# Layer 3's output projection: the gate multiplied into the weight once, and its tiles added to x from PSUM

## The chip, the cores and the metric

The kernel runs on one core of a Trainium2 chip. The metric is the device time in microseconds (us) of one execution; shown for the kernel before are the median and the extremes of three runs. One more execution was profiled, and all rows below come from it.

## The reference, cut to what matters

Four batch elements of x (1024 tokens by 128 features) pass four layers. Each layer adds to x a gated attention part and then a gated feed-forward part. The change is in the attention part of layer 3:

```python
h = _layernorm(x) * (1 + ca) + sa
x = x + ga * _L3_attn_ref(h, ...)
# in _L3_attn_ref: a delta-rule recurrence over the tokens gives o, and then
o = o.swapaxes(0, 1) * gate          # sigmoid gate, one value a token and channel
return o @ Wo.T + bo
```

`ga` is one row of 128 numbers for each element, worked out at the start from that element's conditioning vector. Since it only scales the columns of the result, ga * (o Wo + bo) is the same as o (Wo ga) + bo ga.

## The kernel before, in words

Each element has its own stretch of SBUF (`arena`, a `Room`) and its own two PSUM banks; x of an element is 8 tiles of 128 tokens (`r.x[:, t, :]`). For every stage and engine there is a generator that yields after each step (`l3_pe`, `l3_act`, `l3_dve`, `l3_pool`), and `element_pe` and its like string the stages together, so that each engine has four streams of steps, one for each element, and a fifth for common work. The order in which an engine takes a step from one of the five is written out by hand: `TURNS` has a string of digits for each engine, a digit for a step, and `play` follows it. Engines work through their own order strictly; what crosses engines is a semaphore for each engine and element, raised by `up` and waited for by `wait_ge`. All transfers are issued by SyncE.

Layer 3's attention takes the tokens in two groups g of four tiles. A group is normalised, projected, and a 128 by 128 triangular matrix is inverted for each tile (`inv_pe`, `inv_act`, `inv_dve`, `inv_pool`). After the inversion (stage mark `l3i`) each tile t goes through a chain between TensorE and VectorE: `e3c`, `e3u`, `e3r` (the recurrent state R), `e3ut`, `e3s` (scores), `e3o` (output), `e3p` (projection by Wo). GpSimd makes `qg`. In this kernel the end of a tile is:

```python
pe.mm(ps[:, 0:128], m.oT, wsm("wo3"))                  # e3p
dve.tt(m.sc, ps[:, 0:128], row("bo3"), ALU.add)        # e3wo, waits for e3p
pool.tt(m.sc, m.sc, r.row(2), ALU.mult)                # waits for e3wo and the gate row
pool.tt(r.x[:, t, :], r.x[:, t, :], m.sc, ALU.add)     # e3out
```

`m.sc` also holds the scores, so the next tile's `e3sc` on VectorE waits for `e3out` of this one. `r.row(2)` is the gate row, spread over all partitions by a transfer. After the last tile, the feed-forward part (`l3f_*`, marks `f3`) starts with VectorE's statistics of all 8 tiles (`features_dve`), which wait until all engines have left the attention (`enter(dve, b, "l3")`). Its expert weights are fetched by a transfer once the router's index is known. The helpers that record operations are lines 87 (matmul), 90 (transpose), 98 and 99 (activation), 104 (`tt`), 107 (`ts`), 110 (`stt`), 113 (copy) and 130 and 133 (statistics); the profile names these lines.

Of the kernel before, what the change touches and what calls it, by code (L numbers as in the profile page):

```python
# [338 lines left out]
class Delta:  # L339


    def __init__(self, room, l):
# [15 lines left out]
        else:  # L358
            self.hT, self.DT, self.grow = self.a, r.take(512), r.take(512)
            self.S, self.R = r.take(128), r.take(128)  # L360
            cc = r.take(44)
# [19 lines left out]
class Ffn3:  # L381
    def __init__(self, room):
# [9 lines left out]
    "pe": ("2000000000000120002230001222000112200011100211012003013211003031110332001332322330320113213131222121"  # L392
          "1333222011133020000112103211133320042330100300213103322000203332002200300100003001200100032022202021"
          "0011000230032021022113112213312210002232011011312222110311031101122101101011221210112122011311311221"
          "0112113100332221123221101131122112123003312233332031003302003000130332210100120030003320030211033011"
          "1002000223300123203320230310002133000330220330030011120001200221011020300313304001233023110313322112"
          "3111032001003220001222001222011121001211000220222001302220130011320011212212213332121220200333031201"
          "0323123122111331331300323122301233213103313232311102132122121213001122331111300211333303223021233311"
          "0223101333003230320000023113310331332032200223321100022320123300313330023103322231003321033300030113"
          "3002231122020021023211303332200131301130201332122311311302220312110320112111100213221000122213301322"  # L400
          "1310300300113210221100301221133022223132321110310320220113320000012211023221133113230113000132022313"
          "2221312112232110010031133030323133112211303112012222211031023111332022333312002330200202302211331313"
          "1330210302321223100222200230011332033311230220030200330110111303010223332203310033211000202002301201"
          "1110032001100011033102301100300111211200012200221310001112001111230221001222112200333110221003111003"
          "3200022001312032221003122331231120332332011222302221203210012013220121122121213100122013333121331122"
          "0111130233223123200331233312001121223022022203133122113203310013223231212202232123001233221233000331"
          "3102211120331230033133233031032310100301303110333113313221323012301330221003333121330010122310302330"
          "1100221003003320330122022230200130011200210021101132030022012000220220023021213002110302022200023332"
          "0211111322030120022232211322110112323113233311223131222111221101202110023132211021101322121200223110"
          "1231322333202213332321311132321121213311222133223322030220012000230300033303003300030320010310000110"  # L410
          "3001110011000333110333110133201011100100110131031110331001330001322332210032002221112333011231303222"
          "0011022002220030032211132311003033231113002330332223321103302302121212202011122201221123112221221131"
          "2112110132333011232022223301112233203023020030200122231222330130020013301301322200333300233222300231"
          "3303312203110030303330113323302332011300330213120023300110333020300303130303331133223232313332200132"
          "2010012210122103112211221112211221102322233122022331100112002120111300213302100110003300023033200123"
          "2320023333011022311311300003300133300033302230032220033332201333130011211001310300311113321131221133"
          "2232213231221033122100112200122111122211210221200221332221113331023132211311010330312213033023302332"
          "2323033131102312332233213332311221303331303003103311031332323012313330231132022332202000220120011100"
          "2310302303112033300330011003033300233103120011000222010002210210331103033001011031201101100310311201"
          "1020113310130212121110033221323230321022103320133110233221231233012210231200213112013322103033122312"  # L420
          "3021313122213312331230021322021233233202302211320032111320321402310230223210023002302312320130033103"
          "2322230212120011003011322100121103311003331132230320201122012102443311022311220120012110221313313231"
          "1322103321223032213301330220013130213302213032213243013231323301131002310233122301301423012311203323"
          "0122321322331234313231223232000020230232331113111031333120002121120221332023311133231010322033320002"
          "220333312232322223333133000110211"),
    "dve": ("4000000000000000440111424242222222001122222230011133303233401000031221110020200113121003111000422202"
           "3300133330211001112000003131211321300000121111032000033233321212230033331142102122000030030032330120"
           "0000100011133232223231112110000101102113222000000333330112121320113333210123331221213311101110324211"
           "3322111102220222210122333300222220333001222311333000333222333230022333212211223220020111112110013332"
           "1023021333123333313210112211011101212012111212230000310112001120001211330000020100001100111011020000"  # L430
           "1132331111011110300002300030000000223000130001001100112000300311002302011332013000200130030000222222"
           "2211122222222200000003132000000212110000002232111130031311110023210302212211300100333100233321020322"
           "0320301022121112332132031031233120000022220100101220001020122213111222233321113122231122233331203032"
           "1111001102322220023333031133031331321202103023002333310210001001113232310012122131313222102111022332"
           "3131133111333132323220032100020333333211110332000003333003300032202332332302111110331220033202220133"
           "3311203032213003003331311122200211110033110010333300033130013222220003122220002113333112310221222211"
           "0000102122220311333221121133333220010012332332123331111120322233311112103102002021330102131112020332"
           "3101000313131210021322221310332203103112021123210123023131220031200013010121102320212112320133311102"
           "0223022231110232211333122211123010331133313323000001003222321121131112211320002023002330003133310002"
           "2113300122223330032222233300003033111203322110301011301122222332002002211310111333331001122130130222"  # L440
           "0003311133011000300330111122300020110222322113302003100233003212222110200000011110000001331330202111"
           "0012220110210120020113002111201110222210100121112222000200112110022311023331033333011220000100012013"
           "2133333223312033010333222032231122311333322223221122232122011101222220232110031100000111222111132203"
           "2000003331000130033213112112223131013213322210212110013233222333220030022223330220233311022311112221"
           "1133232220130022311221302211131113333110003103301310033311122232232332311100033300033133003311211123"
           "3032133301100321333112230033311122022022200223133331132230003030332012001000200222211103001222002203"
           "3232033101000033212111002020020110332030002211212200012000022332122030030311321321103332302202330210"
           "2020212123100212120123023232312231311123231121233131112212223111212122311132221113002331111200202223"
           "0002010112202231311120011311203330000003321333322200200000003322022200113311100223001220121101111100"
           "0100000000013110010033321233111111102001003021111311202310321000103330333111211111111111113223330222"  # L450
           "2222220023212311112222122022212231022233311113331000332222222222322212133322321300003020000003323222"
           "2133302231332322320021110233333333333001223330013111313310030111132300333333330003333333333233333313"
           "3322323311333333230031333003312222222323223333001120310000332311111330210120031011120110322033120223"
# [2676 lines left out]
```

## Time and profile before

| what | us |
|---|---|
| median of three runs | 1737.48 |
| lowest and highest run | 1735.43 and 1738.29 |
| span of the profiled execution (first to last instruction) | 1734.0 |
| TensorE matmul busy | 1698.0 (98%) |
| TensorE weight load busy | 1300.6 (75%) |
| VectorE busy | 1234.6 (71%) |
| GpSimd busy | 1218.5 (70%) |
| ScalarE busy | 1088.9 (63%) |

Of the profiled execution nothing but the span is recorded as its time; the span is 3.5 us below the median of the three timed runs, and differences between the two kernels are read as differences of the same kind of time. Matmuls are pipelined and their ends are modelled, so that the busy share of TensorE says less than the distance between the starts of its instructions. PE is TensorE's matmuls, PEld its weight loads, DVE is VectorE, ACT ScalarE, POOL GpSimd. An fp32 matmul of the program shows as two instructions of PE, a transpose as one.

### The profile page before, as it was taken

To read this page: it belongs to the slowest core of one execution; us is meant where nothing else is said; L and a number is where in the kernel's file an instruction comes from. 1 tells how busy PE (TensorE), PEld (TensorE's weight loads), DVE (VectorE), ACT (ScalarE), POOL (GpSimd) and SP (SyncE) were. 2 spreads that over 40 slices of the span, in tenths; PEclk is the share of its full clock that TensorE was granted. 3 is DMA by queue.
4 is the path that set the end of the run, shared out by engine and by line. 5 is a ranking of instruction groups with operands and counts; after the bars stand their busy time and mean duration, and the time that the engine had idled before them with its cause. 6 is when DMAs were issued, how large, how long until landed. Compare 5 with 4: busy or idle time off the path is not lost.

```text
span 1734.0 us, 31744 instructions
## 1 busy us (share of the span) xinstructions
PE 1698.0 (98%) x10006; PEld 1300.6 (75%) x10006; DVE 1234.6 (71%) x4490; ACT 1088.9 (63%) x2904; POOL 1218.5 (70%) x1771
## 2 busy tenths in 40 slices
PE   8999999999999999999999999999999899999998
PEld 5788888876667676676666677767788787788976
DVE  7864335688987988988899866445566766578773
ACT  6555226556677678777776786446546666665656
POOL 5655649898878987888789785135347876666667
PEclk9999999999999999999999999999999999999999
DMA  7100000010000000000000000000000001000002
GB/s 254 71 29 1 1 2 3 3 51 1 1 1 1 1 1 1 1 1 1 1 1 1 1 11 6 1 1 7 2 3 3 1 18 31 21 1 2 2 2 73
DMA packets 24027, 26.70 MB, mean 15 GB/s; under 512 B 3492, under 2 KB 20772, under 8 KB 23476
## 3 DMA queue, kind: packets, MB, share of 16 engines
q1 hardware_dynamic: 23860, 24.67, 4.4%
q8 instruction: 81, 1.33, 0.3%
q14 instruction: 86, 0.70, 0.1%
HBM read 22.52 MB, written 2.15 MB: 14 GB/s over the span
## 4 chain that ended last, share of the span: by engine, by line
PE 80%; POOL 6%; DVE 6%; ACT 4%; issue 2%; DMA 0%; SPq 0%; POOLq 0%; ACTq 0%; DVEq 0%
PE ps L87 74%; PE ps L90 7%; POOL arena L104 6%; ACT arena L98 4%; DVE arena L104 2%; DVE arena L110 1%; DVE arena L130 1%; DVE arena L147 1%; ACT arena L99 0%; DVE arena L133 0%; ACT L98 0%; DVE arena L107 0%; DMA arena<-in_x 0%; DVE arena L136 0%; DVE ps L147 0%
## 5 line engine op out<-in xcount | busy, mean ns | idle before, releaser
L104 POOL TENSOR_TENSOR arena<-arena 128x512 f32<-128x512 f32 (+6 forms) x836 | 715.5, 869 | 278.4 <-DVE arena L110 96.9
L98 ACT ACTIVATE arena<-ps 128x128 f32<-128x128 f32 (+11 forms) x1204 | 338.6, 326 | 394.1 <-PE ps L87 287.8
L87 PE MATMUL ps<-arena 128*128 128x128 f32 (+4 forms) x2792 | 441.0, 291 | 10.0 <-DVE arena L104 3.5
L87 PEld LDWEIGHTS ps<-arena 128*128 128x128 f32 x2792 | 373.3, 191 | 97.9 <-issue 46.5
L104 DVE TENSOR_TENSOR arena<-ps,arena 128x128 f32<-128x128 f32 (+4 forms) x696 | 312.9, 468 | 176.0 <-PE ps L87 163.6
L98 ACT ACTIVATE arena<-arena 128x128 f32<-128x128 f32 (+1 forms) x836 | 321.2, 439 | 51.3 <-POOL arena L104 39.6
L87 PE MATMUL ps<-arena,moe 128*128 128x256 f32 (+1 forms) x960 | 288.2, 439 | 0.0
L87 PE MATMUL ps<-arena,cst 128*128 128x504 f32 (+2 forms) x768 | 283.6, 489 | 2.2 <-ACT arena L98 1.1
L98 ACT ACTIVATE arena<-ps,cols 128x512 f32<-128x512 f32 x324 | 216.8, 688 | 103.3 <-PE ps L87 96.5
L104 POOL TENSOR_TENSOR arena<-arena,cst 128x144 f32<-128x144 f32 (+7 forms) x536 | 186.2, 356 | 93.0 <-ACT arena L98 57.4
L110 DVE SCALAR_TENSOR_TENSOR arena<-ps,arena 128x128 f32<-128x128 f32 (+1 forms) x476 | 156.6, 364 | 120.4 <-PE ps L87 94.2
L90 PE MATMUL ps<-cst,arena 128*128 128x128 f32 (+1 forms) x1296 | 231.4, 274 | 6.9 <-ACT arena L98 4.0
L87 PEld LDWEIGHTS ps<-moe,arena 128*128 128x128 f32 x1728 | 202.1, 192 | 21.7 <-issue 14.9
L104 POOL TENSOR_TENSOR arena<-arena,mhalf 128x4 f32<-128x4 f32 (+1 forms) x140 | 150.2, 1073 | 93.0 <-DVE arena L147 89.2
L87 PEld LDWEIGHTS ps<-arena,moe 128*128 128x128 f32 x960 | 172.3, 190 | 51.2 <-issue 25.0
L90 PEld LDWEIGHTS ps<-cst,arena 128*128 128x128 f32 (+1 forms) x1296 | 157.7, 142 | 64.8 <-issue 24.6
L87 PE MATMUL ps<-moe,arena 128*128 128x128 f32 x1728 | 204.8, 275 | 0.0
L147 DVE TENSOR_REDUCE arena<-arena 128x4 f32<-128x8 f32 (+3 forms) x368 | 180.1, 519 | 17.2 <-POOL arena L104 9.6
L87 PEld LDWEIGHTS ps<-arena,cst 128*128 128x128 f32 x768 | 133.0, 190 | 77.8 <-issue 38.8
L104 POOL TENSOR_TENSOR arena<-arena,rows 128x512 f32<-128x512 f32 (+1 forms) x132 | 141.2, 1071 | 25.1 <-PE ps L90 15.9
L130 DVE BATCH_NORM_STATS2 arena<-arena 128x6 f32<-128x128 f32 x544 | 141.6, 275 | 20.7 <-POOL arena L104 10.8
L87 PE MATMUL ps<-arena,wf 128*128 128x512 f32 x256 | 127.7, 597 | 0.4 <-ACT arena L98 0.4
(120 smaller groups left out, 1756.5 us busy)
## 6 DMA issues: line engine op xcount, KB each, us to landing
rows<-in_rows SPq DMA_DIRECT2D x1, 2253.0 KB, 14.2
arena<-in_x SPq DMA_DIRECT2D x8, 256.0 KB, 5.3
wf<-in_wf SPq DMA_DIRECT2D x2, 1024.0 KB, 6.6
arena<-in_L_ffn_W SPq DMA_DIRECT2D x8, 256.0 KB, 2.9
out_dram<-arena SPq DMA_DIRECT2D x8, 256.0 KB, 2.7
wmod<-in_wmod SPq DMA_DIRECT2D x4, 384.0 KB, 7.7
arena<-kept SPq DMA_DIRECT2D x24, 64.0 KB, 2.9
arena<-kept SPq DMA_DIRECT2D x8, 192.0 KB, 3.0
```

The lines of the kernel that those rows point to most:

```text
L87: return UNSENT if self.e is None else self.e.matmul(out, lhsT, rhs, start=start, stop=stop)
L90: return UNSENT if self.e is None else self.e.transpose(out, in_, ident)
L98: return self.e.activation(out, in_, func, bias=bias, scale=scale)
L104: return UNSENT if self.e is None else self.e.tensor_tensor(out, a, c, op)
L110: return UNSENT if self.e is None else self.e.scalar_tensor_tensor(out, a, s, c, op0, op1)
L130: return UNSENT if self.e is None else self.e.bn_stats(out, a)
L147: return self.e.tensor_reduce(out, a, AX.X, ALU.add, negate=negate)
```

## The change

In `Delta`, the class of the buffers, `wog` takes 128 more columns. On GpSimd, the first group of an element computes Wo times the gate row into `wog`, and bo times the gate row into the gate row's own place; at the head of each group it adds that row to the group's four tiles of x in one instruction (`e3start`). TensorE's `e3p` multiplies by `wog` and waits for `e3wog`. VectorE adds the projected tile from PSUM to x itself. The two GpSimd instructions of each tile are gone, and with them the wait of `e3sc` for `e3out`.

```diff
-            cc = r.take(44)
+            cc, self.wog = r.take(44), r.take(128)
...
-                    pe.mm(ps[:, 0:128], m.oT, wsm("wo3")).then_inc(*pe.up(b, "e3p", b, t))
+                    pe.wait_ge(*at("e3wog", b))
+                    pe.mm(ps[:, 0:128], m.oT, m.wog).then_inc(*pe.up(b, "e3p", b, t))
...
-                    if t:
-                        dve.wait_ge(*at("e3out", b, t - 1))
-                    elif g == 0 and i == 0:
+                    if t == 0:
                         dve.wait_ge(*at("e3gt", b, g))
...
-                    dve.tt(m.sc, ps[:, 0:128], row("bo3"), ALU.add).then_inc(
-                        *dve.up(b, "e3wo", b, t, free=(b, "e3p", t)))
+                    dve.wait_ge(*at("e3start", b, g))
+                    dve.tt(r.x[:, t, :], r.x[:, t, :], ps[:, 0:128], ALU.add).then_inc(
+                        *dve.up(b, free=(b, "e3p", t)))
...
                     if i == 0:
                         enter(pool, b, ("l3i", g))
+                        if g == 0:
+                            pool.wait_ge(*arrives(f"gate3_{b}"))
+                            pool.tt(m.wog, wsm("wo3"), r.row(2), ALU.mult).then_inc(*pool.up(b, "e3wog", b))
+                            pool.tt(r.row(2), row("bo3"), r.row(2), ALU.mult).then_inc(*pool.up(b))
+                            pool.wait_ge(*pool.last(b))
+                        yield
+                        xg = r.x[:, 4 * g:4 * g + 4, :]
+                        pool.tt(xg, xg, over(r.row(2)), ALU.add).then_inc(*pool.up(b, "e3start", b, g))
+                        yield
...
-                    pool.wait_ge(*at("e3wo", b, t))
-                    pool.wait_ge(*arrives(f"gate3_{b}"))
-                    pool.tt(m.sc, m.sc, r.row(2), ALU.mult).then_inc(*pool.up(b))
-                    pool.wait_ge(*pool.last(b))
-                    pool.tt(r.x[:, t, :], r.x[:, t, :], m.sc, ALU.add).then_inc(*pool.up(b, "e3out", b, t))
-                    yield
```

All four strings of `TURNS` are new as well. TensorE's has 3303 digits for 3333, VectorE's 3831 for 3861, ScalarE's 2115 for 2145 and GpSimd's 1134 for 1180. In each string 30 of the missing digits are 6 for each of the five parts; a turn of a part that has run out does nothing. GpSimd's other 16 are the four steps that its stream of an element has fewer. About 60% of the places hold another digit, but the shifts are local: on TensorE the k-th turn of an element stands at the same place in the middle, and nine in ten stand within 4 to 6 places of where they stood.

## Rows read from the trace of the kernel before

**Rows 1.** Part 1 of the page: busy time of each engine, whole span.

```profile
PE 1698.0 (98%) x10006; PEld 1300.6 (75%) x10006; DVE 1234.6 (71%) x4490; ACT 1088.9 (63%) x2904; POOL 1218.5 (70%) x1771
```

**Rows 2.** Windows: stretch, its us, busy us (instructions) PE, PEld, DVE, ACT, POOL, clock, DMA.

```profile
1440.00:1655.00 215.00, 211.55 (x1521) 179.65 (x1519) 154.36 (x569) 137.33 (x496) 140.33 (x346) 1.00 0.04 10
1655.00:1700.00 45.00, 39.56 (x269) 31.59 (x268) 34.84 (x176) 28.05 (x66) 25.38 (x49) 1.00 0.06 13
1700.00:1734.00 34.00, 28.73 (x184) 21.63 (x182) 10.96 (x30) 17.49 (x29) 27.34 (x23) 0.98 0.28 78
```

**Rows 3.** Timeline of TensorE near 1699 us: start, us, instruction, count.

```profile
1699.19 2.05 PE L87 MATMUL ps<-arena 128*128 128x128 f32 x16
```

**Rows 4.** Waits, 1440 to 1655 us: who on whom, us, times, longest.

```profile
ACT arena L98 <- POOL arena L104: 11.5, 11, 3.1
...
PEld ps L87 <- ACT arena L98: 5.6, 12, 0.9
...
PEld ps L87 <- DVE arena L104: 3.0, 8, 0.7
PEld ps L90 <- ACT arena L98: 2.7, 8, 1.0
...
PEld ps L87 <- POOL arena L113: 0.5, 1, 0.5
```

**Rows 5.** Waits, 1655 to 1700 us.

```profile
PEld ps L87 <- ACT arena L98: 2.2, 3, 1.6
PEld ps L87 <- DVE arena L104: 2.1, 4, 0.6
...
DVE arena L130 <- POOL arena L104: 1.2, 1, 1.2
```

**Rows 6.** The chain that ended last, from 1655 us: start, us, what.

```profile
1669.18 0.10 DVE arena L113
1669.28 0.11 issue
1669.39 0.48 DVE arena L130 x2
...
1695.46 2.54 ACT arena L98 x5
1698.13 2.90 ACT arena L98 x7
...
1708.53 20.34 PE ps L87 x126
```

**Rows 7.** Groups by shape on GpSimd, 1440 to 1734 us: busy, mean ns, idle.

```profile
L104 POOL TENSOR_TENSOR arena<-arena 128x128 f32<-128x128 f32 x108 | 48.4, 458 | 26.7 <-DVE arena L104 23.1
L104 POOL TENSOR_TENSOR arena<-arena 128x512 f32<-128x512 f32 x36 | 42.0, 1174 | 4.0 <-DVE arena L104 1.3 <-DVE arena L110 1.0
...
L104 POOL TENSOR_TENSOR arena<-arena,cst 128x128 f32<-128x128 f32 x36 | 14.5, 409 | 3.6 <-ACT arena L98 2.2
```

**Rows 8.** The same on VectorE.

```profile
L104 DVE TENSOR_TENSOR arena<-ps,rows 128x128 f32<-128x128 f32 x96 | 24.1, 280 | 9.1 <-PE ps L87 8.8
...
L104 DVE TENSOR_TENSOR arena<-arena,ps 128x128 f32<-128x128 f32 x5 | 1.4, 276 | 4.0 <-PE ps L87 4.0
```

**Rows 9.** Timeline of element 3's last tile and what follows it.

```profile
1691.53 0.29 DVE L104 TENSOR_TENSOR arena<-ps,rows 128x128 f32<-128x128 f32 x1
...
1691.90 0.99 POOL L104 TENSOR_TENSOR arena<-arena 128x128 f32<-128x128 f32 x2 [1.82 <-DVE arena L104]
...
1692.97 0.49 DVE L130 BATCH_NORM_STATS2 arena<-arena 128x6 f32<-128x128 f32 x2 [1.16 <-POOL arena L104]
...
1697.40 0.20 POOL L104 TENSOR_TENSOR arena<-arena 128x8 f32<-128x8 f32 x1
```

**Rows 10.** Timeline of element 0's tiles 0 and 1: GpSimd's pair, the next scores.

```profile
1523.82 1.00 POOL L104 TENSOR_TENSOR arena<-arena 128x128 f32<-128x128 f32 x2
...
1525.78 0.29 DVE L104 TENSOR_TENSOR arena<-ps,arena 128x128 f32<-128x128 f32 x1 [0.31 <-PE ps L87]
```

**Rows 11.** Timeline from element 0's first projection after the inversion to its first `e3p`.

```profile
1512.30 0.63 POOL L104 TENSOR_TENSOR arena<-arena,cst 128x4 f32<-128x4 f32 x3
1515.05 1.65 POOL L104 TENSOR_TENSOR arena<-arena,mhalf 128x8 f32<-128x8 f32 x1 [2.12 <-DVE arena L147]
...
1513.00 1.02 PE L87 MATMUL ps<-arena,sm 128*128 128x512 f32 x2
...
1521.32 0.82 PE L87 MATMUL ps<-sm,arena 128*128 128x128 f32 x4
```

**Rows 12.** Line 107 on VectorE, 1440 to 1734 us (ns min/median/max), and its longest.

```profile
L107 DVE TENSOR_SCALAR arena<-arena x28: 210/347/1167, 1442.8 to 1709.5; 128x128 f32<-128x128 f32 x20, 1x8 f32<-1x8 f32 x8
...
L107 DVE TENSOR_SCALAR arena<-arena 128x128 f32<-128x128 f32 x20 | 8.6, 428 | 4.2 <-POOL arena L104 4.1
...
1698.38 1.54 DVE L107 TENSOR_SCALAR arena<-arena 128x128 f32<-128x128 f32 x2
...
1698.57 5.02 POOL L104 TENSOR_TENSOR arena<-arena 128x512 f32<-128x512 f32 x4 [0.96 <-DVE arena L110]
```

More of the change, by code:

```diff
@@ L391 @@
 TURNS = {
[L392 to L453, printed above, removed]
-           "2102211110310022322332222021232222001333333333100203300023301000133221003333122001122333133133122301"
-           "1222100003220112031022311330103330113031210033002322313223001112203311013300123003122201233302031122"
-           "0201102331100300000000001200002330013220001313223103000112212211232231113333113133322102133111111111"
-           "1131131211213111121303301100120000023300220000000320332220222222322222222200223132000023330032223313"
-           "3011111111111111111033003330333331333233330033331031101133301111200022222222222222222223100111130001"
-           "3333333333333333322002120332202012010300110330130130331012300223110122333032203113022101033210021330"
-           "1122011233201111022233100103313000110212122133022312032101320320213232100231321321123122003211230231"
-           "2302133003222131131222222200321133320011322112323333333022011302023101320213013302123311223031401331"
-           "0222001330011302312013233121001210231301230123012312043230123210002300000030020310000323012310002032"
-           "1111111111111111232112301120032031222222222222222322011000311311113222233323333333333333334411330330"
-           "2222222312330333333213211000200033012141132240201333322233231"),
@@ new lines @@
+    "act": ("0404401204002020312222111110203333334111103220000320030040110030000212010323002301001102212200220203"
+          "3010211221333122132101013211301120211302112120112102111322013111312123121323023030020010330311000023"
+          "0103110000132010323210302332000130200102301021022012030003112031122331301020022200012131211010200202"
+          "2020302331011213122321202003300312011132311333202302002333310113210311212022023113331110112331220333"
+          "3212230000300213011313133202302120202030231330321311312000033133301310233212220210020220322133011331"
+          "1230223211333302131021211100132330212212300131210000122203111232323313101320222000001231211103310233"
+          "3232212112111000100320312333123010211110220301310233320032022202311311133320113020220022012113203333"
+          "1123031001100003123222233023310301010132210221021000003121011101120202030332101110100120022120221112"
+          "3330102133002000332203210123112331132302223020023302101231123211202310002101311211013232203323133001"
+          "0222222132113110323310203122222112110330230113310322121220230303310303101130131333130322221323102033"
+          "3323110031122012300003023303232221230010010211303120200000222102323031023020200300121312231322202121"
+          "2111331332322230321112111001000121221211213212000032011233332223221023131111113233101023220221002001"
+          "2230003300133011030220103010313310011201231103212001010211031033312033123012200000222110203320103212"
+          "3313203213001101032203032033013333322311132212321111231023231221033111332103110201230022223232230022"
+          "3013202230032312221301300310133022301031233010032303232113202013333032003331300203330133230331220001"
+          "1202101221111120321222201133020232130103310103102032120330100332223131110211300023030000332223221333"
+          "0102113333100021111302322312013320021012231120111232002021113213332212312330013131300320220313121303"
+          "1123322331210131033323113030022311302333210120302230122201300122003130231311231012303033100133231330"
+          "0121023022000203132132013132310101331023113131121223031122332233221302320012032310320322031321203203"
+          "3302021003122110310120101310012323022121201220021120312010303331212330032210313221122311133112011303"
+          "2322133032222030231322323333111330323011232330020203200111131010101220112012131220023233313332231230"
+          "303322021223333"),
@@ new lines @@
+    "pool": ("4201004203012021002030020002113011123030024314111300320122010233301212112332201313322311100003200202"
+          "3231103310020300002330000320200011222112221111312020210111123112100001220121111112210113131302113232"
+          "2321100021303003133021011320330013102323003222332033002222133021002322130312333012313013201220032101"
+          "0223133320131231232033122301300213111323003013023310322301320203201113112332031023022103221213031321"
+          "3301203120132210013210230122313130211203120003132300032121220303111210301013320201301003122210212012"
+          "0231012030011233301232323211202013210301201132302030212123232011131231303130021303132220332130220110"
+          "0230102301202200333203311210231221312120321110213000323212002000100031111311131113123222223222022322"
+          "3033303130301330333333133332201002100000002200110011201011232212012301230001202131223112231122322000"
+          "1201002103033010301300313230230233233013311011302211201131122023211232112232232211133333213301233303"
+          "3032033232313013100100030200102002230010110310130310120111011132121233233211332022321323231322233122"
+          "3303220133201000300202302010031103111020101102202112120312221031231313312221133232033232203213233310"
+          "3203331230122132331001012332120323"),
```

107 lines of the change are left out of this document (73 added, 34 removed).

## The prediction

> **What bounds the kernel now.** I read the busy shares first, then the windows of layer 3, then the waits of TensorE's weight loads there, and last the chain and single tiles in the timeline. TensorE is busy for 98% of the span, every other engine for 75% or less [rows 1]. The 98% needs the next view: 16 matmuls of 128 columns in a row take 2.05 us, and with the last one's own length of 0.28 us off that is 1.77 / 15 = 0.118 us from start to start [rows 3]. A matmul's row is more than twice as long, so short waits of TensorE hide inside "busy". Layer 3 with its feed-forward part fills 1440 to 1734 us. From 1655 to 1700 TensorE starts 269 matmuls in 45 us, 6.0 a us, against 1521 in 215, 7.1 a us, before [rows 2]. That stretch is where waits are dense: only the last tiles' chains and the heads of the feed-forward parts are left, and little else can be put between.
>
> What TensorE can win there is in the waits of its weight loads, without the rows that blame issue. From 1440 to 1655 they add up to 14.3 us (nine rows, the largest 5.6, 3.0 and 2.7; GpSimd is blamed in one, for 0.5) [rows 4]. From 1655 to 1700 they add up to 9.7 us (again nine rows, the largest 2.2 and 2.1) [rows 5]. So 24.0 us is all that layer 3 can give as long as the matmuls are the same. After that the chain is one piece of TensorE, 126 matmuls in 20.34 us from 1708.53 [rows 6]: from there on nothing but work.
>
> **The change part by part.**
>
> *TensorE.* `e3p` multiplies by another 128 by 128 operand of the same shape: 0. The new wait for `e3wog` stands in TensorE's one queue, so all four elements would wait behind it. Element 0's first projection after the inversion starts at 1513.00 and its first `e3p` at about 1521.3; GpSimd is idle from 1512.93 to 1515.05 in between [rows 11]. The product takes 0.41 us (nearest row: a 128x128 product of two SBUF operands, 409 ns [rows 7]). It has some 8 us, so I take 0. If GpSimd came a whole foreign piece of 1.65 us later [rows 11] there would still be room; the upper bound is that product behind a 1.65 us piece with no cover, 2.1 us, for each of four elements, 8.2 in all.
>
> *GpSimd.* Gone are 2 instructions for 32 tiles, 64 x 0.458 = 29.3 us [rows 7]. New are two 128x128 products an element, 8 x 0.409 = 3.3 us, and two adds of 128x512 an element, 8 x 1.174 = 9.4 us [rows 7]. That is 16.6 us less of the 193 us that GpSimd works from 1440 to 1734 [rows 2]. TensorE's weight loads are held by GpSimd for 0.5 us in that stretch [rows 4], so I count 0 for it. From the other side: ScalarE waits for GpSimd for 11.5 us there, 11 times [rows 4], and if all of that vanished and reached TensorE one to one, it would be a gain of 11.5 us; I stay at the row of TensorE's own, which is the nearer one.
>
> *VectorE.* 32 adds from PSUM and a bias row (280 ns) become 32 adds from x and PSUM (276 ns) [rows 8]: 0.1 us less in all, so 0. The new wait for `e3start` is for an add that GpSimd makes at the head of the group, four matmul-and-VectorE rounds before the first `e3p` needs it; 0 by the same 8 us.
>
> *The wait of `e3sc` for `e3out`.* It looks like the heart of the change, but it ends nothing. For element 0's tile 1 GpSimd's pair ends at 1524.82, while VectorE starts the scores at 1525.78 and is released by TensorE [rows 10]. That is among the closest cases of 28; the lists of waits of both stretches have no row in which line 104 on VectorE waits for GpSimd. Worth 0.
>
> *The path from the last `e3p` to the statistics.* Here something real goes. For element 3 VectorE's add ends at 1691.82, GpSimd's pair runs from 1691.90 to 1692.89, and the statistics start at 1692.97 after VectorE has idled 1.16 us [rows 9]. After the change they can start right behind the add, 1.1 us earlier. For element 0 the same hop is hidden: VectorE worked for the others until 1669.28 and started the statistics at 1669.39 [rows 6]. In the end stretch only the one wait of 1.2 us is put down to GpSimd [rows 5]. What is late next for element 3? GpSimd's scale is ready at 1697.60 [rows 9], and ScalarE's normalising starts at 1698.13 because five other activations end at 1698.00 [rows 6]. So with ScalarE's order as it is, 0.1 us of the 1.1 gets through; with it turned, 1.1. Both ends stay in the range; I take the middle, 0.6 us, since ScalarE's string is new too.
>
> *The turns.* The strings move steps by a few places all over the kernel. No row shows a string at work that has not run. The bounds are nothing and the 24.0 us of layer 3's waits on the side of a gain, and on the other a loss of about the same size as any gain that shifts of four to six places can make. I take a gain of 1.9 us, 8% of the 24.0, nearer to nothing than to the ceiling, because the steps that wait now are the ends of dependent chains (one matmul, one VectorE step, one matmul), which shifts by a few places cover only if another element has work ready, and near the end none has.
>
> *Sum.* 0 + 0 + 0 - 0.6 - 1.9 = -2.5 us. On the profiled execution that is a span of 1731.5 for 1734.0; on the runs shown, whose median lies 3.5 us above that span, 1737.5 - 2.5 = 1735.0.
>
> **A rule that speaks against it.** GpSimd's adds become fewer but longer, and a long one can stand in VectorE's way. Line 107's SBUF to SBUF scaling takes 347 ns in the median and once 1167 ns; that one starts at about 1698.75, just behind the start of four GpSimd adds of 128x512 at 1698.57 [rows 12]. The row shows 0.82 us lost behind one long add. The Trainium skill, SBUF — State Buffer, section Who interferes with whom, says that VectorE and GpSimd share one pair of SBUF ports, locked for a whole instruction, and that `tensor_scalar` in a two-port mode takes part in it while an add with one SBUF and one PSUM operand does not. The trace agrees with the first half; that the new add from PSUM stays out of it no run here shows yet. By the row alone the price is at most 8 x 0.82 = 6.6 us on VectorE, and I put it in the rival below rather than in the sum, for the 20 normalising steps of the stretch take 8.6 us together, 428 ns in the mean [rows 12], so that most of them meet no long add although 36 additions and products of 512 columns run there [rows 7].
>
> **The rivals.**
>
> *Faster: the lighter GpSimd and the new order take a quarter or more of the waits.* For it: GpSimd loses 16.6 us of work where ScalarE and VectorE wait on it now, and TensorE is so full that each wait saved anywhere is time saved. Against it: GpSimd is blamed for 0.5 us of TensorE's waits [rows 4]. A quarter of 24.0 is 6.0 us: 1731.5.
>
> *Slower: GpSimd's long adds.* Eight adds of 1.17 us, at the head of each group, stand in GpSimd's queue ahead of other elements' inversion steps and hold VectorE's scalings and scans. For it: the 1167 ns row. Against it: VectorE is busy for 154 of 215 us in the main stretch [rows 2] and can catch up while TensorE works for other elements. It decides the sign if more than 2.5 / 8 = 0.31 us of an add reaches TensorE beyond what is won, and it is measurably slower from (2.5 + 3.5) / 8 = 0.75 us. With the whole 0.82 us and none of the turns' gain: 1737.5 - 0.6 + 6.6 = 1743.5, and about 1742 when some is caught up.
>
> *No change: the chain does not notice.* The hop of 1.1 us ends in ScalarE's queue, and the turns win as much as they lose: 1737.5.
>
> **How the numbers follow.** About 0.2%, 3.5 us, is what a measurement of this kernel can tell from no change, so faster means under 1734.0 and slower over 1741.0. Forecast 0.45, its own range 1733 to 1737; of it 0.09 lies under 1734.0. Faster rival 0.31, no change 0.11, slower rival 0.13. So faster 0.31 + 0.09 = 0.40, the same 0.36 + 0.11 = 0.47, slower 0.13. The range runs from 1729, where the faster rival takes a third of the 24.0 us (8.5 with the hop), to 1741.5, where half of the long adds' price reaches TensorE; outside are the far half of the slower rival and the tail of the faster one, some 0.2 together.
>
> **What would show it.** The GpSimd rows of 128x128 in 1440 to 1734 fall from 108 to 44, those of 128x512 rise by 8. VectorE's rows from x and PSUM rise from 5 to 37 at about 0.28 us. The statistics of element 3 follow the last add without a wait for GpSimd. TensorE's waits from 1655 to 1700 fall to about 8 or 9 us from 9.7. Wrong would be: weight loads or matmuls that wait for GpSimd at the first `e3p` of an element; several scalings of line 107 above 0.8 us beside the new adds; or a span that differs by more than 6 us with the waits of layer 3 unchanged, for then the new turns elsewhere have done it and not the edit.

## The result and the profile after

The kernel after takes 1777.75 us in the median (1776.98 to 1778.19, 4 runs) against 1736.45 in the same session; the ratio is 1.0236 [1.0222, 1.0251]. It is slower by 41 us. Forecast were 1735.0 in 1729.0 to 1741.5, with 0.13 on slower. Times here are medians of the fast executions: one of ten in each of e5, e6 and e7 below was slow (1773.11, 1945.87 and 1777.70 us) and is left out.

The page's first part after, answering to [rows 1]:

```profile
span 1776.4 us, 31673 instructions
...
PE 1725.9 (97%) x10006; PEld 1305.5 (73%) x10006; DVE 1229.6 (69%) x4490; ACT 1084.1 (61%) x2904; POOL 1201.2 (68%) x1723
```

The counts say that the edit is there: TensorE has its 10006 matmuls as before, GpSimd 48 instructions fewer (64 gone, 16 new). The groups by shape, layer 3 only (1462.5 to 1776 us), answer to [rows 7, 8], as forecast: 108 products and adds of 128x128 became 44, 36 of 128x512 became 44, VectorE's adds of x and PSUM went from 5 to 37.

```profile
L104 POOL TENSOR_TENSOR arena<-arena 128x512 f32<-128x512 f32 x44 | 52.2, 1190 | 9.5 <-DVE arena L110 4.5 <-DVE arena L104 3.0
L104 POOL TENSOR_TENSOR arena<-arena 128x128 f32<-128x128 f32 x44 | 20.0, 457 | 28.6 <-PE ps L87 17.1 <-DVE arena L104 9.5 <-ACT arena L98 1.1
...
L104 DVE TENSOR_TENSOR arena<-arena,ps 128x128 f32<-128x128 f32 x37 | 10.5, 283 | 9.1 <-PE ps L87 8.7
```

Where the time went is seen with TensorE's instruction count as the clock. Number 8000 starts at 1434.2 us before and at 1456.8 after. Up to there no step of layer 3's changed part has run, and the code is the same in both. Windows before (columns as in [rows 2]):

```profile
0.00:1434.20 1434.20, 1413.07 (x8001) 1063.46 (x8002) 1029.44 (x3692) 902.62 (x2302) 1020.87 (x1344) 1.00 0.04 15
1434.20:1734.00 299.80, 284.89 (x2008) 237.17 (x2006) 205.14 (x799) 186.24 (x603) 197.61 (x428) 1.00 0.07 19
```

and after:

```profile
0.00:1456.80 1456.80, 1431.45 (x8000) 1066.14 (x8001) 1022.49 (x3691) 899.08 (x2302) 1019.58 (x1346) 1.00 0.04 14
1456.80:1776.00 319.20, 294.44 (x2008) 239.34 (x2006) 207.16 (x799) 185.04 (x603) 181.65 (x379) 0.99 0.07 18
```

22.6 us are lost in identical code, over the same 8000 matmuls; the other 19.8 of the span's 42.4 come in layer 3 and behind its last matmul. Of the 22.6, 18.4 stand in TensorE's *busy* column: the matmuls are no more and no longer, but they start farther apart. The loss grows steadily: 3.9 us at matmul 1000, 7.3 at 2000, 11.6 at 4000, 17.9 at 6000. There is no single place.

What it is made of can be counted in the traces. For each TensorE instruction that waits, take the end of the last instruction it waits for, and the moment at which it could have started behind the matmul ahead of it. Call it late if the first comes less than 0.1 us before the second, or after it. Before, 231 are late; after, 376. The price of a lateness is the same in both:

| operand ready, against the matmul's turn | before: count, mean us lost | after |
|---|---|---|
| up to 0.1 us ahead | 89, 0.035 | 143, 0.036 |
| up to 0.1 us behind | 33, 0.11 | 83, 0.12 |
| 0.1 to 0.2 us behind | 44, 0.26 | 54, 0.23 |
| 0.2 to 0.5 us behind | 38, 0.43 | 66, 0.43 |
| more than 0.5 us behind | 27, 0.81 | 30, 0.85 |

So the longest waits hardly changed; new are 142 more of up to 0.5 us. The late ones lose 81.4 us after and 56.2 before. Over all matmuls the time beyond the natural spacing (the 20th percentile for each kind of matmul) is 128.5 us for 89.7, so they make 25.2 of 38.8 us. Of the rest, some 12 us stand at the one or two matmuls right behind a late one, and some 3 us in 6.8 us at half clock that before does not have (from 116.0 and from 1553.0 us; the second is shown at the end).

One of the late steps, in layer 1. TensorE and VectorE before (start, us, instruction):

```profile
448.28 0.41 PE L87 MATMUL ps<-arena 128*128 128x144 f32 x2
448.52 0.53 PE L87 MATMUL ps<-arena,cst 128*128 128x216 f32 x2
448.89 0.27 PE L90 MATMUL ps<-cst,arena 128*128 128x128 f32 x1
...
447.50 0.27 DVE L104 TENSOR_TENSOR arena<-ps,arena 128x128 f32<-128x128 f32 x1
...
448.11 1.16 DVE L104 TENSOR_TENSOR arena<-ps,arena 128x504 f32<-128x504 f32 x2
```

The transpose at 448.89 belongs to element 2 and reads what VectorE wrote at 447.50. Directly ahead of it TensorE has matmuls of elements 3 and 0, and element 1's multiply on VectorE (448.11) comes behind. The same steps after:

```profile
454.62 1.78 PE L87 MATMUL ps<-arena,cst 128*128 128x504 f32 x4
456.64 0.44 PE L90 MATMUL ps<-cst,arena 128*128 128x128 f32 x2 [0.25 <-DVE arena L104]
...
455.37 0.18 DVE L133 BATCH_NORM_AGGREGATE arena<-arena 128x2 f32<-128x6 f32 x1
455.70 0.88 DVE L104 TENSOR_TENSOR arena<-ps,arena 128x504 f32<-128x504 f32 x2
```

VectorE now has element 1's 504-column multiply ahead of element 2's step. The multiply waits for TensorE until 455.67, so VectorE idles from 455.55, although element 2's inputs were ready at 455.19. The row at 455.70 joins two instructions; the second is element 2's step, which ends at 456.58. TensorE's string, too, was turned: the transpose stands directly behind the matmul, without the other elements' steps, and starts 0.41 us late. A shift of a place or two on each engine meets here.

The 38.8 us counted above end with the start of TensorE's last matmul, which comes 38.9 us later than before; the span grew by 42.4. The other 3.5 us lie behind that matmul. The issues of the last output transfers, before and after:

```profile
1727.89 2.16 SPq L152 DMA_DIRECT2D out_dram<-arena  x3
...
1767.35 5.06 SPq L152 DMA_DIRECT2D out_dram<-arena  x7
```

SyncE issues the eight outputs in the order of the elements, two for each. After, the second half of element 0 is written only at 1767.33 us, and six others queue behind it, five of them of tiles written up to 25 us earlier. The last is issued at 1771.55, though its tiles were written at 1769.60; before, the last one went out as soon as its tiles were written (1729.66 and 1729.68). The new turns let element 0 end late and leave SyncE's order as it was. e2 and e3 below, with the new turns in layer 3, have the same end, 8.9 us from the last matmul's start; before, e1 and e4 have 5.4. No run changes SyncE's order alone.

### The profile page after: what moved, and what is told of

Read it like the earlier page. It is cut to its first block, busy times and chain, and to the rows that moved or that the text cites. A ratio compares the mean times of both kernels' runs of the same rounds, so it can differ in the third digit from the quotient of the medians.

```text
span 1776.4 us, 31673 instructions
## 1 busy us (share of the span) xinstructions
PE 1725.9 (97%) x10006; PEld 1305.5 (73%) x10006; DVE 1229.6 (69%) x4490; ACT 1084.1 (61%) x2904; POOL 1201.2 (68%) x1723
## 4 chain that ended last, share of the span: by engine, by line
PE 75%; DVE 10%; POOL 7%; ACT 6%; issue 2%; DMA 0%; SPq 0%; POOLq 0%; DVEq 0%; ACTq 0%
PE ps L87 69%; POOL arena L104 7%; PE ps L90 6%; ACT arena L98 4%; DVE arena L104 3%; DVE arena L130 1%; DVE arena L110 1%; DVE arena L147 1%; ACT L98 1%; DVE arena L124 1%; DVE arena L107 1%; DVE arena L133 1%; ACT arena L99 0%; DVE arena L136 0%; DMA arena<-in_x 0%
## 5 line engine op out<-in xcount | busy, mean ns | idle before, releaser
L104 POOL TENSOR_TENSOR arena<-arena 128x512 f32<-128x512 f32 (+6 forms) x780 | 696.3, 907 | 269.3 <-DVE arena L110 82.2
L98 ACT ACTIVATE arena<-ps 128x128 f32<-128x128 f32 (+10 forms) x1204 | 337.3, 326 | 403.3 <-PE ps L87 294.0
L87 PE MATMUL ps<-arena 128*128 128x128 f32 (+4 forms) x2856 | 460.9, 293 | 15.9 <-DVE arena L104 5.1
L87 PEld LDWEIGHTS ps<-arena 128*128 128x128 f32 x2856 | 384.0, 192 | 113.7 <-issue 48.9
L87 PE MATMUL ps<-arena,cst 128*128 128x216 f32 (+2 forms) x768 | 289.8, 492 | 1.6 <-DVE arena L104 0.7
L104 POOL TENSOR_TENSOR arena<-arena,cst 128x144 f32<-128x144 f32 (+8 forms) x536 | 185.2, 354 | 117.4 <-ACT arena L98 73.7
L90 PE MATMUL ps<-cst,arena 128*128 128x128 f32 (+1 forms) x1296 | 237.1, 276 | 11.2 <-ACT arena L98 4.1
L87 PEld LDWEIGHTS ps<-moe,arena 128*128 128x128 f32 x1728 | 203.4, 193 | 22.7 <-issue 13.7
L90 PEld LDWEIGHTS ps<-cst,arena 128*128 128x128 f32 (+1 forms) x1296 | 158.7, 142 | 81.4 <-issue 28.5
```

Source lines behind the costliest of these rows:

```text
L87: return UNSENT if self.e is None else self.e.matmul(out, lhsT, rhs, start=start, stop=stop)
L90: return UNSENT if self.e is None else self.e.transpose(out, in_, ident)
L98: return self.e.activation(out, in_, func, bias=bias, scale=scale)
L104: return UNSENT if self.e is None else self.e.tensor_tensor(out, a, c, op)
```

## The experiments

All ratios are to the kernel before in the same session. "Behind" is the start of TensorE's instruction of that number, against the same in the trace of before (1434.2 and 1728.6 us); it is read from one execution of each kernel, and what follows the last matmul is not in it.

| kernel | median us | ratio, 95% interval | behind at 8000, at the last | late |
|---|---|---|---|---|
| after | 1777.75 | 1.0236 [1.0222, 1.0251] | 22.6, 38.9 | 376 |
| e1: edit, old turns | 1740.71 | 1.0028 [1.0016, 1.0039] | 0.7, 5.9 | 233 |
| e2: old code, new turns | 1790.71 | 1.0315 [1.0298, 1.0332] | 23.1, 52.4 | 369 |
| e3: edit, new turns from layer 3 on | 1755.02 | 1.0115 [1.0098, 1.0132] | 0.1, 15.0 | 283 |
| e4: edit, new turns up to layer 3 | 1762.32 | 1.0153 [1.0136, 1.0170] | 20.5, 26.2 | 328 |
| e5: e1, GpSimd's adds in gaps | 1737.31 | 1.0006 [0.9996, 1.0016] | 1.9, 3.6 | 233 |
| e6: edit, turns by two traces | 1737.44 | 1.0006 [0.9996, 1.0016] | 2.4, 0.1 | 212 |
| e7: old code, turns by two traces | 1739.06 | 1.0019 [1.0009, 1.0029] | 1.7, 1.0 | 238 |
| e8: after, TensorE's string mended | 1764.32 | 1.0165 [1.0148, 1.0182] | 14.8, 25.7 | 338 |
| e9: after, VectorE's string mended | 1764.63 | 1.0165 [1.0148, 1.0182] | 13.8, 26.3 | 335 |
| e10: after, all strings mended | 1741.47 | 1.0027 [1.0014, 1.0039] | 1.3, 5.0 | 225 |
| e11: edit, turns by five traces | 1732.39 | 0.9979 [0.9970, 0.9989] | -3.0, -4.6 | 229 |
| e12: old code, turns by five traces | 1736.78 | 1.0004 [0.9995, 1.0013] | 2.5, 1.4 | 218 |

### Code and turns apart: e1 to e4

```diff
 # e1: the code of after
-TURNS = those of after
+TURNS = those of before; GpSimd's without its 32 e3out steps, and with e3wog and e3start
+        where each inversion had ended
 # e2: the code of before with the turns of after, the e3out steps put back
 # e3: the code of after; turns as e1 up to 1434 us, then as after
 # e4: the code of after; turns as after up to layer 3, then as e1
```

> The changed code with the turns of the kernel before on TensorE, VectorE and ScalarE; GpSimd's string is the old one without the 32 turns of the removed pair and with the new steps put in where each element's inversion had ended in the trace of before. Theory 1 (the new turns cost the 41 us, the edit nothing): 1735, within 3 of before. Theory 2 (the turns cost what is lost before layer 3, 22 us, and the edit costs the 16 us lost in layer 3): about 1752. Theory 3 (the edit costs it all through something global): about 1777.

> The code of before with the new turns on TensorE, VectorE and ScalarE; GpSimd's string is the new one with the removed pair's turns put back where VectorE's addition ended in the trace of after, without the new steps. Theory 1: about 1777, within 5 of after. Theory 2: about 1759 (22 us over before). Theory 3: about 1736.

> The changed code; every engine follows the old turns up to 1434 us of the old trace (before any step of layer 3's attention), and the rest in the order of the new turns. Theory 1: the 16 us of layer 3 alone, about 1752. Theory 2: the same, about 1752, since the edit is in. If the order before layer 3 matters only through how far apart the elements are when they enter it, it is not additive: under 1740 or over 1765.

> The changed code; every engine follows the new turns up to 1457 us of the new trace, and the rest in the order of the old turns (GpSimd's as in the first run). Theory 1: the 22 us lost before layer 3 alone, about 1758. Theory 2: 22 + 16, about 1775.

The new turns on the old code lose it all, and more. The new turns ahead of layer 3 cost 21.6 us (e4 - e1), and the changed code with the new turns from layer 3 on costs 19.4 (1755.02 - 1735.66). The sum is 41.0 for 41.3 measured in after (1777.75 - 1736.45, its own session). The edit with old turns costs 5.05 us (1740.71 - 1735.66). If the same 5.05 are in e3, the new turns within layer 3 cost 14.3 (e3 - e1); but e3 places GpSimd's new pieces otherwise, and e2, which has none of them, is as far behind as after at matmul 9562 (36.7 us for 36.6). So the turns make 36 to 41 of the 41 us. The turns are the cause, over the whole kernel. All four times lie above theory 1's numbers: e1 by 5.7 us, more than the 3 allowed, and e4 by 4.3, since the edit with the old turns is not free (next section); e3 by 3.0, since its 16 us for layer 3 left out what follows the last matmul. Theories 2 and 3 are farther off in e1 and e2. e2 missed theory 1's 1777, within 5, by 14. Up to matmul 9562 it keeps level with after, although its code is the old one. Its other 13 us come only in the last 100 us, where its clock is at 0.50 for 24 us in three stretches from 1708.9 us on; what starts them no run isolates.

### The 5 us of the edit itself: e1 and e5

In e1, 4.6 us of it arise between 1512 and 1582 us. Its timeline there, GpSimd and TensorE:

```profile
1539.18 0.73 POOL L104 TENSOR_TENSOR arena<-arena,cst 128x256 f32<-128x256 f32 x1 [0.88 <-DVE arena L110]
1539.87 0.42 POOL L104 TENSOR_TENSOR arena<-sm,arena 128x128 f32<-128x128 f32 x1
1540.24 0.46 POOL L104 TENSOR_TENSOR arena<-rows,arena 128x128 f32<-128x128 f32 x1
1540.78 1.33 POOL L104 TENSOR_TENSOR arena<-arena 128x512 f32<-128x512 f32 x1
1542.07 1.17 POOL L104 TENSOR_TENSOR arena<-arena,cst 128x256 f32<-128x256 f32 x3
...
1543.50 1.67 PE L87 MATMUL ps<-arena 128*128 128x128 f32 x8 [1.89 <-POOL arena L113]
```

The rows at 1539.87 to 1540.78 are element 1's new products and add, 2.2 us. They stand ahead of the second half of element 3's inversion start (1542.07), which TensorE needs at once and element 1's add does not, for its first `e3p` comes at 1553.65. TensorE waits 1.89 us, and then its clock falls. Windows of e1:

```profile
1538.00:1543.90 5.90, 4.01 (x24) 2.85 (x23) 3.86 (x11) 1.69 (x6) 4.79 (x12) 1.00 0.01 1
1543.90:1547.30 3.40, 3.40 (x18) 3.40 (x17) 0.87 (x3) 1.78 (x8) 1.21 (x7) 0.50 0.00 0
1547.30:1550.00 2.70, 2.70 (x27) 2.70 (x26) 2.14 (x7) 2.14 (x9) 1.01 (x4) 0.99 0.00 0
```

The granted clock is 0.50, the 1.2 GHz level, for 3.4 us. In these 12 us TensorE starts 69 matmuls. e5 moves the products and adds into gaps of GpSimd:

```diff
 # GpSimd's order, element 1, first group (all eight groups likewise)
-  el3 inv_v(0), el1 e3wog, el1 bo*gate, el1 e3start, el3 inv_v(1), el2 inv(1), ...
+  el3 inv_v(0), el3 inv_v(1), el2 inv(1), ..., el3 inv(1), el1 e3wog, el1 bo*gate, el2 inv(2), el1 e3start, ...
```

> The edit with the old turns, as in e1_edit_old_turns (1740.7 us), but GpSimd's new products and adds stand in gaps that GpSimd has in the trace of the kernel before (1.3 to 4.8 us wide, each ahead of the first e3p that needs them), not at the moment at which each inversion ended. Theory: the 5 us that the edit lost with the old turns are GpSimd's one queue, the new add of 1.3 us ahead of another element's inversion step, and the clock that fell behind TensorE's stall; so 1735 to 1738 us, no TensorE stall over 1 us near 1543, no stretch at half clock there. Rival: the edit costs by itself (longer adds beside VectorE, the new wait of e3p); then it stays at 1740 to 1741 us wherever the adds stand.

1737.31 us, inside the expected stretch, ratio 1.0006 [0.9996, 1.0016]: no difference from before can be measured. In the profiled execution TensorE's last matmul starts 3.6 us behind before; 1.6 of them were lost in the first 90 us, where the clock was at half level once more than before. The same 12 us in e5:

```profile
1538.00:1550.00 12.00, 12.00 (x97) 10.95 (x96) 9.67 (x30) 6.79 (x28) 9.17 (x30) 1.00 0.00 1
```

97 matmuls, full clock. From matmul 8000 on, e5 loses 1.7 us for 5.2 in e1. So most of the 5 us was GpSimd's one queue and the clock behind it, and the edit, well placed, costs and wins no more than these runs can tell (1.0006, within 0.0010).

### Are the old turns merely hard to beat? e6 and e7

Turns for e6 to e12 were made by shifting steps, and keeping a shift if, by the durations measured in the traces named, TensorE would start earlier; no time here comes from that reckoning. e6 stands as far from the old turns as after does (2.2, 2.6, 1.7 and 1.2 places in the mean on TensorE, VectorE, ScalarE and GpSimd; after 2.1, 3.1, 1.8 and 2.0).

```diff
 # e6: the code of after (e7: of before)
-TURNS = old
+TURNS = old, some 80% of TensorE's steps shifted by a few places
```

> The edit with a third set of turns, made from the old ones: steps of all four engines shifted by a few places so that fewer TensorE steps would find their operand late by the durations in the traces of the kernel after and of e1_edit_old_turns. Theory: it is the number of TensorE steps whose operand comes less than 0.1 us before their turn or after it that makes the time (231 in the kernel before, 376 after, with the same stall for the same lateness); a set of turns with fewer such steps is faster than the kernel before, 1715 to 1728 us. Rival: any other order loses some 20 us or more, because the old one fits the chip's own durations and a shift of some steps changes these (port, clock); then 1745 to 1775 us. Second rival: the waits of the kernel before are dependent chains that no order removes; then 1733 to 1738 us.

> The code of the kernel before, with turns made in the same manner from the old ones by the durations in the traces of the kernel before and of e2_new_turns_old_code. Theory: the edit is worth next to nothing to TensorE, which is the bound; so within 4 us of e6_edit_turns_by_slack. Rival: the shorter hop from the last e3p and GpSimd's 16.6 us less of work are worth something once the order fits; then e6 is faster than this by more than 4 us. Other rival: the edit costs by its long adds; then this one is faster than e6 by more than 4 us.

e6's theory failed: it has 212 late steps and is no faster. Its time lies in the second rival's stretch (1733 to 1738). The first rival fell clearly: an order just as far from the old one loses nothing. It is not the distance from the old order that costs. The count of late steps is only a rough measure: in e6 the stalls of all TensorE instructions add up to 89.5 us, in before to 89.7, in after to 128.5. Between e6 and e7, 1.6 us apart, the code makes no difference that can be told.

### Mending the new turns: e8, e9, e10

```diff
 # the code and turns of after, but
-"pe"     (e8), "dve" (e9), all four (e10): as in after
+"pe"     45% of the steps moved, 0.75 places in the mean   (e8)
+"dve"    54% of the steps moved, 1.25 places               (e9)
+all four 1.0 to 1.8 places                                 (e10)
```

> The kernel after; of its turns only TensorE's string is changed: 45% of its steps stand elsewhere, 0.75 places away in the mean, so that fewer of them come up before their operand by the durations of the traces of after, e1 and e6. The three other engines keep the new turns. Theory: the new turns lose because TensorE's queue comes to steps whose operand is 0 to 0.5 us late; putting others ahead regains 8 to 14 us, so 1764 to 1770 us, with about a third of the extra late steps (376 against 231) gone. Rival: the operands are late because VectorE, ScalarE and GpSimd make them late, and no order of TensorE's helps: 1774 to 1778 us.

> The kernel after; of its turns only VectorE's string is changed (54% of its steps, 1.25 places in the mean), in the same manner. Theory: VectorE is the engine behind most of the late operands (it is the releaser of nearly every chain in the solve and the scores), so its order alone regains as much as TensorE's or more, 10 to 16 us: 1762 to 1768 us. Rival: TensorE's own order was the fault; then less than 4 us.

> The kernel after with all four strings of its new turns changed in this manner (1.0 to 1.8 places in the mean, half of the 1.8 to 3.1 by which the new turns stand off the old ones). Theory: nothing but the order of steps a place or two apart makes the loss, so nearly all of it comes back: 1735 to 1745 us, with 210 to 250 late steps. Rival: part of the loss is in the coarse order (which element is ahead in which stage), which shifts of this size leave; then 1750 to 1765 us.

All three times came out as the theory said: 13.4 us back by TensorE's string alone (1777.75 - 1764.32), 13.1 by VectorE's alone, 36.3 by all four. e8 and e9 share one mechanism from its two ends: the operand is earlier, or the step that needs it later. The stalls of TensorE fall from 128.5 us to 116.3, 117.8 and 96.9. About a quarter of the extra late steps went in e8 (expected: a third) and in e9, all of them in e10. e10's time includes 13.6 us at half clock (from 150.9, 1359.2 and 1690.3 us) that before does not have; its start has 3.4 us less of it than before.

### Better than both? e11 and e12

```diff
 # e11: as e6, but durations of five traces;  e12: the same for the code of before
```

> The edit with turns arranged as in e6_edit_turns_by_slack (1737.6 us), but by the durations of five traces instead of two, so that an arrangement which leans on one trace's chance durations is left. Theory: e6 gained nothing because it leaned on such durations; 1725 to 1733 us. Rival: the waits that are left in the kernel before are dependent chains that no order removes; 1734 to 1738 us.

> The counterpart of e11_edit_turns_five_traces (ratio 0.9979 to the kernel before): the code of the kernel before, with turns arranged in the same manner by the durations of five traces (before, e2, e5, e7, e11). Theory: e11's 4 us come from the turns, and the edit is worth nothing to TensorE, which is the bound; so 1731 to 1735 us, a ratio of 0.997 to 0.9995. Rival: the edit wins them, by the shorter hop from the last e3p and GpSimd's 16.6 us less of work, once the order lets it; then this kernel stays at 1736 to 1739 us, as e7_old_code_turns_by_slack did (1739.1).

e11 is faster than the kernel before, 0.9979 [0.9970, 0.9989], inside its expected stretch, and faster by some 45 us than after. e12 is not told apart from before; its theory (1731 to 1735) failed, and its time lies where the rival that credits the edit had it. The traces don't bear that rival out. From matmul 8000 on, where the edit acts, e11 gains 1.6 us on before and e12 1.1. The rest of their distance, 5.5 of 6.0 us, lies ahead of it, where the code is the same and only the two fitted orders differ; 3.1 of it in the first 1000 matmuls, in which e12's clock is at half level for 10.2 us in two stretches and e11's for 3.4. Read in the same way, e6 gains 2.3 us from matmul 8000 on and e7 0.7. These are single traces of orders that differ, so what the edit is worth in a well-fitted order stays open, between nothing and some 2 us. Why e12 gained nothing from five traces is open too. Here is e11's window from matmul 8000 on, with 298.6 us against 299.8 before and 319.2 after:

```profile
0.00:1431.20 1431.20, 1409.47 (x8001) 1064.38 (x8002) 1019.22 (x3691) 903.93 (x2304) 1020.61 (x1345) 1.00 0.04 15
1431.20:1729.80 298.60, 285.40 (x2008) 237.67 (x2006) 210.18 (x799) 184.37 (x603) 184.29 (x379) 0.99 0.07 19
```

## Why the prediction was wrong, by its own steps

**The turns, the step that failed.** The term was a gain of 1.9 us, with "nothing and the 24.0 us of layer 3's waits" as bounds on one side and "a loss of about the same size as any gain that shifts of four to six places can make" on the other. Measured: a loss of 36 to 41 us, 21.6 ahead of layer 3 and 14.3 to 19.4 from there to the end, 3.5 of it behind TensorE's last matmul. The old code with the new turns (e2) shows it without the edit. Two things were wrong. The text says that the strings move steps all over the kernel, and then prices layer 3 only, a sixth of the span. And the loss was bounded by the waits that are there now. Present waits bound what can be *won*; how much can be lost hangs on how many steps can *become* late. TensorE has 2659 waiting instructions, and before, 765 of them had their operand only 0.1 to 0.5 us ahead of their turn, so that a neighbour's step of half a microsecond in front of the producer makes them late. That count could have been made before the result.

**Layer 3's waits.** Forecast was a fall from 9.7 to 8 or 9 us in the late stretch. In the stretches between the same matmul numbers (1463 to 1691.5 and 1691.5 to 1739.5 us) the waits of weight loads without issue add up to 24.2 and 13.7 us, against 14.3 and 9.7 [rows 4, 5]. The largest of each:

```profile
PEld ps L87 <- DVE arena L104: 6.0, 17, 0.7
PEld ps L87 <- ACT arena L98: 5.2, 11, 0.8
...
PEld ps L87 <- DVE arena L107: 4.3, 7, 1.0
...
PEld ps L87 <- DVE arena L104: 4.3, 10, 0.6
PEld ps L90 <- DVE arena L107: 2.5, 4, 1.2
```

The releasers are VectorE and ScalarE, the waits more and not longer. The sign that was named for the failure ("a span that differs by more than 6 us with the waits of layer 3 unchanged") came true in its first half only: more than half of the loss lies outside layer 3, but its waits grew, too.

**TensorE's new wait, 0: right.** No row of layer 3 has a weight load waiting for GpSimd's line 104. In after the four products end 5.9 to 9.2 us ahead of the `e3p` that needs them; e5 has the new wait and no loss that can be told.

**GpSimd, 0: right only if placed.** The instruction counts and durations were near the forecast: GpSimd's busy time from matmul 8000 on fell by 16.0 us for 16.6, and that gained nothing. But the slower rival's mechanism, long pieces ahead of another element's inversion, is real: 5.05 us in e1, and no loss that can be told in e5. That the rival's price was of that size (6.6 at most, about 5 with some caught up) is luck: it was worked out from one VectorE step beside a long add, and what e1 shows is GpSimd's queue holding TensorE. In after itself it is small: the rows of weight loads held by GpSimd have 1.0 us in layer 3.

**VectorE, 0: right.** 283 ns a piece for 276. The Trainium skill, SBUF — State Buffer, section Who interferes with whom, lets an add with a PSUM operand stay out of the port shared with GpSimd, and the trace after agrees: of the 32 adds, the five that lie wholly beside a GpSimd instruction take 278 to 289 ns, the others 256 to 290. Line 107's 20 normalising steps took 401 ns in the mean against 428 [rows 12], one of them more than 0.8 us for two before, so the port price of the slower rival did not come.

**The wait of `e3sc`, 0:** nothing speaks against it, but no run isolates it.

**The hop to the statistics, -0.6: the hop went, the gain did not.** Element 3 after:

```profile
1728.94 0.28 DVE L104 TENSOR_TENSOR arena<-arena,ps 128x128 f32<-128x128 f32 x1
...
1729.35 0.49 DVE L130 BATCH_NORM_STATS2 arena<-arena 128x6 f32<-128x128 f32 x2
```

The statistics start 0.13 us behind the add, for 1.16 us of idling before [rows 9]. In e5, with the old turns elsewhere, the same hop is gone (1694.58 to 1694.71), yet from matmul 9250 to the last the kernel falls 0.7 us farther behind before, not nearer. ScalarE's order behind it is the old one, so this is the end that the prediction put at 0.1.

## What to carry to other kernels

Where four in-order queues follow a written order, price a new order by the whole span and by the steps that are ready just ahead of their turn, not by the waits that can be seen: those bound the gain alone. A new piece on a side engine goes into a gap ahead of its deadline, not to the moment at which its input is ready. Look, too, at what no string covers: SyncE's fixed order of outputs has a part in 3.5 us at the end, because the elements ended in another order. And separate code from order before judging an edit: here the edit alone, well placed, was worth nothing that can be told, and its order cost 36 us or more.

## What the runs showed of the hardware that was not expected

A written order repeats closely: after and e2 stand 22.6 and 23.1 us behind at matmul 8000, e1 and e3 0.7 and 0.1. e4, with the order of after up to there, stands 20.5 behind; the 2 us between them are there by matmul 1000 (1.4 us behind for 3.9), and after has 3.4 us more at half clock on the way.

A TensorE stall can cost twice. Behind the 1.89 us in e1, the clock was at 0.50 for 3.4 us. In after it happens behind shorter ones: TensorE waits 0.73 and 0.41 us at 1550.28 and 1551.50, and the next window has half clock:

```profile
1546.00:1553.00 7.00, 5.66 (x38) 4.33 (x37) 6.04 (x19) 3.61 (x16) 3.86 (x8) 1.00 0.00 0
1553.00:1556.40 3.40, 3.40 (x16) 3.10 (x15) 1.55 (x6) 1.70 (x8) 1.37 (x5) 0.50 0.00 0
```

An operand that is ready exactly at its matmul's turn is already late: such steps lost 0.05 to 0.1 us, those up to 0.1 us ahead still 0.035 us in the mean, and only those farther ahead started on time.
